# Moving one index instruction, the expert register loads and the routing steps in a mixture-of-experts kernel

## The chip, the cores and the metric

The kernel runs on one core of a Trainium2 chip. The metric is the device time of one execution in microseconds. The kernel before took 509.22 us (median of three runs, 508.03 to 513.25).

## What is computed

The input is a float32 array of 2 x 1024 tokens of width 128. After a layer norm (`xn`) two branches read it, and the result is `x + recurrence(xn) + ffn(xn)`.

```python
# recurrence branch (a gated linear recurrence over the tokens of a sequence)
h_tilde, k = split(xn @ W + b)
h  = scan(a = sigmoid(-k), b = sigmoid(k) * g(h_tilde))     # written in logs in the reference
r1 = layernorm(xn + h) * gamma + beta
# attention + mixture of experts
c = rmsnorm(xn, g1) @ w_down                       # latent width 64
q, k = rope(split16(c @ wq)), rope(split16(c @ wk)); v = split16(c @ wv)   # 16 heads of 4
o = causal_softmax(q k^T / 2) v
x2 = xn + o @ w_up
t = rmsnorm(x2, g2); probs = softmax(t @ router_w)  # 8 experts
gate = the two largest probs, normalised
y  = sum over the two experts of gate * (silu(t @ w1[e]) * (t @ w3[e])) @ w2[e]   # 128 -> 256 -> 128
r2 = x2 + y
```

## The kernel before

**Order of work.** Every engine follows one list, `SCHEDULE`, which `plan()` (L103) makes by sorting events by a nominal time; each engine's block walks the list and issues its own part of each event. The nominal times only fix the order inside each engine's instruction stream. Each stream is executed strictly in that order, and a wait holds up everything behind it on its engine.

**Stages.** The 2048 tokens are four chunks of 512. First comes causal attention, in 16 units (four chunks by four groups of heads): `fill` computes scores for the row maxima (PE, then VectorE L825), `step` computes them again for the exponential (PE L1139, ScalarE L685), GpSimd masks the diagonal (L578), `pv` (L1157) multiplies by v. Unit 12 is the first unit of chunk 3, and units 12 to 15 are the last four. While chunk n+1 is in attention, chunk n passes `post`: `oTT`, `up`, `rms2`, `tT`, `router`, then 19 small `gate` steps on VectorE (one of them, number 2, an exponential on ScalarE) which pick two experts for each token.

**Routing.** The tokens are sorted by expert in two parts: part 0 is chunks 0 to 2, part 1 is chunk 3. For a part there are one PE event `pos`, 16 dependent VectorE steps `posd`, and then `disp`: GpSimd indirect DMAs (L616), 24 for part 0 and 8 for part 1, which scatter the rows to a DRAM array `slots`. When all of a part have landed, SyncE's `xsload` (L459 to L467) loads the slots back into SBUF (`xs`) in pieces. A row carries in column D a number from which the row of the result follows. One VectorE instruction for each part (L984) turns these numbers into the index array `yidx`; it waits for all pieces of its part.

**Experts.** There are 46 tiles of 128 slots, 31 of part 0 and 15 of part 1, each of one expert. Tile i passes `mT` (PE transpose, L1216), `mTe` (ScalarE, L702), `mU` (PE, gate and up product with the expert's weights, L1227), `mS` (ScalarE silu, L710), `mX` (VectorE product, L991), `mH` (PE transpose, L1237), `mHe` (VectorE copy, L997), `mD` (PE down product, L1247), `mY` (ScalarE scale into `ysb`, four buffers, L717) and `mP` (GpSimd indirect DMA to `y_rows`, L624). On PE the order is mH(i-1), mD(i-2), mT(i+1), mU(i). `mU` needs the expert's offset in a register: `value_load` (L1223) reads it from `eoff`. `mY` of tile i waits for the store of tile i-4. `yload` (SyncE L477) and `fin` (VectorE L1045, L1048, SyncE L482) fetch and add the results of a chunk; `yload` of chunks 0 to 2 waits until all 31 tiles of part 0 are stored, and VectorE has `fin` of chunk 0 between mHe(36) and mX(37).

**Recurrence.** It runs beside the tiles, one chunk at a time: `ak`, `ah` (PE L1257), tanh and sigmoids on ScalarE (L727 to L743), a product and a scan on VectorE (L1002, L1008, L1013), transposes `hT` (L1264), statistics `ystat` (VectorE L1025, L1028, GpSimd L630, L632), `yn` (VectorE L1033, GpSimd L637, L640) and `acc` (L1040).

**Where the index instruction stands.** L984 is issued at the event `xsload`, the same at which SyncE issues the loads. In VectorE's stream that is, for part 0, in unit 15 of the attention, with `oT` of unit 14, `pvout` and `oT` of unit 15 next. For part 1 it is between mX(24) and `acc` of chunk 2; behind `acc` come the first recurrence operation of chunk 3 (L1002), mHe(24) and mX(25).

## Time and profile before

| | |
|---|---|
| median of 3 runs | 509.22 us (508.03 to 513.25) |
| the profiled execution, its own time | 509.05 us |
| its span, first to last instruction | 507.3 us |
| busy PE, DVE, ACT, POOL | 398.7, 321.4, 259.8, 214.6 us |
| mean granted TensorE clock | 0.947 |

PE is TensorE's matmul side and PEld its weight loads, DVE is VectorE, ACT ScalarE, POOL GpSimd, SP SyncE. A row names the line of the kernel (L984), what is written and what is read (`yidx<-xs`). Attention lasts until about 361 us of the span; the expert tiles and the recurrence follow, the last tile's product is stored at 499.6 us, and the last result chunk is written after that. In the timeline a number in square brackets is the idle time of the engine before the row, with what ended it. A clock of 1.00 is full speed, 2.4 GHz, and 0.50 is half of it.

### The profile page before, as it was taken

The page shows a single profiled execution, that of the slowest core. Times are in us where ns is not written, and L with a number is a line of the kernel's source. Part 1 is how long each engine was busy: PE and PEld are TensorE (multiplying, and loading weights), DVE is VectorE, ACT ScalarE, POOL GpSimd, SP SyncE. Part 2 cuts the span into 40 slices and gives each one's busy share as a digit, 9 for nine tenths or more (in the row PEclk, how much of TensorE's full clock was granted, in tenths as well). Part 3 has the DMA queues.
Part 4 walks back from the last instruction along what each step waited for, and adds up shares of the span by engine and source line. Part 5 has one row for each costly group of instructions (what it writes and reads, how often), then busy time and mean ns, then how long its engine had stood idle before and what let it go on. Part 6 is the DMA issues. An engine that isn't in the chain of part 4 may idle for free.

```text
span 507.3 us, 7932 instructions
## 1 busy us (share of the span) xinstructions
PE 398.7 (79%) x2611; PEld 198.6 (39%) x2644; DVE 321.4 (63%) x641; ACT 259.8 (51%) x516; POOL 214.6 (42%) x312
## 2 busy tenths in 40 slices
PE   3474979899888988897798998977689779449890
PEld 1243444334434342554343433212256446235450
DVE  1848549887877957576998799600264776146451
ACT  2121835566466656764455666656535654414440
POOL 6514262222631314354123306781166367816652
PEclk9978989999999999999999999989987998959996
DMA  3052193000001000010000000116000001130432
GB/s 103 0 193 119 42 186 58 1 1 0 2 0 43 2 0 1 12 32 2 1 2 1 0 1 23 53 42 175 1 16 16 21 20 47 33 88 13 127 103 62
DMA packets 27030, 20.82 MB, mean 41 GB/s; under 512 B 3209, under 2 KB 25805, under 8 KB 26864
## 3 DMA queue, kind: packets, MB, share of 16 engines
q1 hardware_dynamic: 23248, 15.83, 12.0%
q0 software_dynamic: 2496, 4.24, 2.6%
q8 instruction: 23, 0.38, 0.3%
q10 hardware_dynamic: 1248, 0.26, 0.3%
q14 instruction: 15, 0.12, 0.1%
HBM read 9.87 MB, written 9.25 MB: 38 GB/s over the span
## 4 chain that ended last, share of the span: by engine, by line
PE 43%; DVE 20%; POOL 12%; ACT 11%; issue 8%; DMA 4%; SPq 0%; ACTq 0%; POOLq 0%; another core or an unknown queue 0%; DVEq 0%
PE pv L1157 10%; DVE negm L825 9%; PE s L1139 7%; ACT P L685 5%; PE s L1227 5%; POOL slots L616 4%; PE s L1113 4%; ACT qkT L665 2%; PE s L1110 2%; POOL y_rows L624 2%; PE pv L1247 2%; PE misc L1081 2%; PE s L1237 2%; PE s L1115 2%; POOL P L578 1%
## 5 line engine op out<-in xcount | busy, mean ns | idle before, releaser
L685 ACT ACTIVATE P<-s 128x512 f32<-128x512 f32 (+1 forms) x304 | 165.9, 574 | 106.0 <-PE s L1139 99.6
L825 DVE TENSOR_REDUCE negm<-s 128x1 f32<-128x640 f32 (+6 forms) x176 | 176.9, 1024 | 52.1 <-PE s L1115 50.5
L1139 PE MATMUL s<-q2T,kpad_words 128*128 128x512 bf16 (+3 forms) x367 | 102.3, 329 | 8.1 <-ACT P L685 5.2
L578 POOL TENSOR_SCALAR_AFFINE_SELECT P<-P 128x512 f32<-128x512 f32 x64 | 41.0, 642 | 120.4 <-ACT P L685 120.2
L1157 PE MATMUL pv<-P,vaug 128*32 128x512 f32 (+3 forms) x768 | 83.5, 507 | 8.4 <-POOL P L578 8.2
L1113 PE MATMUL s<-kpad_words,qkT 128*128 128x128 bf16 (+3 forms) x254 | 70.2, 310 | 6.6 <-DVE negm L825 5.0
L624 POOL DMA_INDIRECT y_rows<-ysb,yidx x46 | 48.6, 1056 | 52.5 <-ACT ysb L717 43.7
L1139 PEld LDWEIGHTS s<-q2T,kpad_words 128*128 128x128 bf16 x384 | 33.0, 99 | 74.5 <-ACT P L685 57.0
L1227 PE MATMUL s<-w_all,xT 128*128 x92 | 54.6, 678 | 5.1 <-DVE hid L991 2.3
L1115 PE MATMUL s<-msk,idh 128*128 128x128 bf16 x256 | 54.5, 226 | 1.0 <-DVE negm L825 0.9
L1110 PE MATMUL s<-kpad_words,qkT 128*128 128x512 bf16 x114 | 43.6, 382 | 11.0 <-DVE negm L825 9.9
L1237 PE MATMUL s<-idf,hid 128*128 128x128 f32 x92 | 19.4, 294 | 23.7 <-DVE hid L991 23.7
L616 POOL DMA_INDIRECT slots<-t_rows,idx x32 | 31.1, 972 | 10.0 <-issue 8.0
L1113 PEld LDWEIGHTS s<-kpad_words,qkT 128*128 128x128 bf16 x256 | 26.0, 102 | 23.3 <-issue 8.6
L997 DVE COPY hidT<-s 128x256 f32<-128x256 f32 x46 | 19.4, 421 | 24.4 <-PE s L1237 23.9
L717 ACT ACTIVATE ysb<-pv,xs 128x128 f32<-128x128 f32 x46 | 16.8, 365 | 32.1 <-PE pv L1247 31.5
L1115 PEld LDWEIGHTS s<-msk,idh 128*128 128x128 bf16 x256 | 26.0, 102 | 18.0 <-issue 0.9
L1237 PEld LDWEIGHTS s<-idf,hid 128*128 128x128 f32 x92 | 12.6, 150 | 51.8 <-DVE hid L991 37.6
L1247 PE MATMUL pv<-w_all,hidT 128*128 x184 | 30.7, 293 | 1.9 <-ACT ysb L717 1.9
L710 ACT ACTIVATE sl<-s 128x256 f32<-128x256 f32 x46 | 17.6, 382 | 26.1 <-PE s L1227 26.1
L1247 PEld LDWEIGHTS pv<-w_all,hidT 128*128 128x128 f32 x184 | 26.4, 205 | 4.0 <-issue 4.0
L1157 PEld LDWEIGHTS pv<-P,vaug 128*32 128x32 f32 x768 | 15.5, 108 | 27.7 <-issue 17.8
(190 smaller groups left out, 491.7 us busy)
## 6 DMA issues: line engine op xcount, KB each, us to landing
w_all<-in_w_experts SPq DMA_DIRECT2D x1, 3072.0 KB, 10.5
kpad_words<-qkT SPq DMA_DIRECT2D x16, 128.0 KB, 2.4
yg<-y_rows SPq DMA_DIRECT2D x8, 256.0 KB, 3.2
slots<-zrow SPq DMA_DIRECT2D x1, 2015.0 KB, 12.1
xs<-slots SPq DMA_DIRECT2D x3, 585.0 KB, 6.8
xin<-in_x SPq DMA_DIRECT2D x4, 256.0 KB, 4.6
out<-yg SPq DMA_DIRECT2D x4, 256.0 KB, 2.2
slots<-zrow SPq DMA_DIRECT2D x1, 975.0 KB, 16.6
```

The costliest lines, as they stand in the source:

```text
L578: pool.affine_select(out=tri, in_=tri, compare_op=ALU.is_ge, fill=0.0, base=0, pattern=[[0, GH], [1, 128]], channel_multiplier=-1).then_in ...
L616: pool.indirect_dma_start(slots[p], bass.IndirectOffsetOnAxis(ap=idx[p][:, c, tile:tile + 1], axis=0), t_rows[:, tile, c, :], None).then_i ...
L624: pool.indirect_dma_start(y_rows, bass.IndirectOffsetOnAxis(ap=yidx[p][:, li:li + 1], axis=0), ysb[:, i % YBUFS, :], None, bounds_check=2 ...
L685: act.activation(P[:, quad % 2, heads[0]:heads[-1] + 1, 0:w], s2[s % 2][:, 0:w * len(heads)].rearrange("p (j q) -> p j q", q=w), ACT.Exp, ...
L825: dve.tensor_reduce(negm[:, u % 2, t, heads[0]:heads[-1] + 1], src, axis=AX.X, op=ALU.max, negate=True).then_inc(s1_free, 1)
L1110: pe.matmul(s1[f % 2][:, base:base + CHUNK], q, kpad[KPART[n - 1]][:, GH * g + j, :], start=True, stop=True)
L1113: pe.matmul(s1[f % 2][:, base:base + own], q, kpad[KPART[n]][:, GH * g + j, 0:own], start=True, stop=False)
L1115: last = pe.matmul(s1[f % 2][:, base + own - 128:base + own], idh[:, :], msk[:, :], start=False, stop=True)
L1139: last = pe.matmul(s2[s % 2][:, w * i:w * (i + 1)], part[:, GH * g + j, 128 * (kt % TILES):128 * (kt % TILES + 1)], q2T[:, u % 2, CHUNK - ...
L1157: last = pe.matmul(pv[32 * j:32 * (j + 1), CHUNK - w:CHUNK], vaug[:, TILES * (n - n % 2) + kt, col:col + 32], P[:, quad % 2, j, 0:w], star ...
L1227: pe.matmul(hb[i % 3], xT[:, i % 3, :], w_all[:, bass.ds(expert[i], 2 * FF)], start=True, stop=True)\
L1247: last = pe.matmul(yp, hidT[:, i % 3, f, :], w_all[:, bass.ds(expert[i] + (2 * FF + 128 * f), 128)], start=(f == 0), stop=(f == 1))
```

## The change

Four groups of edits. The nominal times below only decide the order in each stream.

1. L984 moves from the event `xsload` to a new event `yidx`, 3.0 after the nominal time of its part's first tile. In VectorE's stream this is behind mHe(0) for part 0 and behind mHe(31) for part 1. SyncE's loads stay at `xsload`.
2. The register load for tile i+1 is issued behind the up product of tile i; only tile 0's is still ahead of its own product.
3. The steps of chunk 2's post and part 0's routing get smaller distances. The first dispatch of part 0 stands 8 nominal units earlier. The 24 dispatches stood from the last masks of unit 13 to the second quarter of unit 15's steps; now four of them stand ahead of unit 13's first mask, four among its masks and those of `m` of unit 14, and the last ones among unit 14's masks.
4. The same for chunk 3 and part 1: `oTT`, `up` and `rms2` come about one tile earlier, `tT` and `router` one to two, the gate steps start ahead of mHe(5) and not ahead of mHe(7) and follow at 0.4 in place of 0.65, the `posd` steps at 0.4 in place of 0.55. The last step that the dispatches wait for (`posd` 12) stands ahead of mHe(12) and not ahead of mHe(18). The eight dispatches of part 1 follow each other at 0.5 in place of 1.2. GpSimd's stream was: mP(16), disp 0, disp 1, mP(17), disp 2, mP(18), disp 3, disp 4, ystat 2, mP(19), disp 5, yn 2, mP(20), disp 6, mP(21), disp 7; it becomes: mP(10), disp 0 to 3, mP(11), ystat 1, disp 4 to 6, yn 1, mP(12), disp 7, mP(13). SyncE's `xsload` of part 1 moves forward with them.

```diff
 POST_LAGS = [[2.3, 4.6, 7.37, 9.55, 11.61, 1.6], [2.3, 4.6, 7.37, 9.55, 11.61, 1.6],
-             [2.3, 4.6, 7.37, 9.55, 11.61, 0.6]]
-DISPATCH = [[1.0, 0.6, 8.0, 1.25], [0.6, 0.55, 8.0, 1.2]]
+             [1.4, 2.8, 5.2, 7.2, 9.0, 0.45]]
+DISPATCH = [[0.8, 0.4, 5.6, 1.25], [0.6, 0.4, 4.4, 0.5]]
...
-LAST_POST_AT = 6.03
-LAST_LAGS = [1.28, 2.56, 6.4, 7.4, 9.21, 0.65]
+LAST_POST_AT = 4.5
+LAST_LAGS = [1.28, 2.56, 5.4, 6.6, 8.0, 0.4]
...
+YIDX_AT = 3.0
...
     for p, chunks in enumerate(PARTS):
+        add(at + MOE_AT + TILE_US * sum(STILES[:p]) + YIDX_AT, "yidx", p)
...
-                elif event == "xsload":
+                elif event == "yidx":
                     p, = at
                     for k in range(len(PIECES[p])):
...
+            def fetch(i):
+                p, li = SLOT_TILES[i]
+                if li == 0:
+                    pe.wait_ge(moe_loaded, 16)
+                    pe.wait_ge(pos_steps, POS_STEPS * (p + 1))
+                expert[i] = pe.value_load(eoff[p][0:1, li:li + 1], min_val=0, max_val=EW * (EXPERTS - 1))
...
                 elif event == "mU":
                     i, = at
                     p, li = SLOT_TILES[i]
-                    if li == 0:
-                        pe.wait_ge(moe_loaded, 16)
-                        pe.wait_ge(pos_steps, POS_STEPS * (p + 1))
-                    expert[i] = pe.value_load(eoff[p][0:1, li:li + 1], min_val=0, max_val=EW * (EXPERTS - 1))
+                    if i == 0:
+                        fetch(0)
                     pe.wait_ge(xt_ready, i + 1)
                     if i >= 3:
                         pe.wait_ge(hid_done, i - 2)
                     pe.matmul(hb[i % 3], xT[:, i % 3, :], w_all[:, bass.ds(expert[i], 2 * FF)], start=True, stop=True)\
                         .then_inc(h_full, 1)
+                    if i + 1 < len(SLOT_TILES):
+                        fetch(i + 1)
```

## Rows read from the trace of the kernel before

**Rows 1.** Waits, whole run: engine, line, waited for: us in total, times, longest.

```profile
DVE yidx L984 <- DMA xs<-slots: 29.1, 2, 14.6
PEld s L1227 <- issue: 11.8, 26, 1.0
```

**Rows 2.** Timeline from 434 to 452 us: start, duration, engine, line.

```profile
438.14 0.72 ACT L737 ACTIVATE rec<-rec,bcols 128x512 f32<-128x512 f32 x1
...
443.28 1.54 SPq L467 DMA_DIRECT2D xs<-slots  x3
...
449.26 0.17 DVE L984 TENSOR_SCALAR yidx<-xs 128x15 uint32<-128x15 f32 x1 [14.46 <-DMA xs<-slots]
...
449.98 0.74 DVE L1002 SCALAR_TENSOR_TENSOR rec<-s,bcols,rec 128x512 f32<-128x512 f32 x1
...
451.44 0.69 PE L1237 MATMUL s<-idf,hid 128*128 128x128 f32 x2 [12.64 <-DVE hid L991]
```

**Rows 3.** Timeline, end of attention, VectorE.

```profile
361.50 0.69 DVE L830 COPY pvs<-pv 128x512 f32<-128x512 f32 x1 [5.81 <-PE pv L1157]
```

**Rows 4.** Windows: PE, PEld, DVE, ACT, POOL busy (instructions), clock, DMA share, GB/s.

```profile
298.00:304.00 6.00, 6.00 (x38) 1.94 (x37) 5.90 (x12) 4.32 (x8) 0.58 (x1) 1.00 0.00 0
328.00:334.00 6.00, 2.68 (x18) 0.91 (x18) 0.00 (x0) 3.19 (x7) 5.14 (x10) 1.00 0.10 33
390.00:410.00 20.00, 16.83 (x76) 9.17 (x74) 14.66 (x51) 13.28 (x32) 8.36 (x10) 1.00 0.07 22
451.40:457.50 6.10, 6.06 (x18) 4.15 (x19) 3.39 (x6) 1.63 (x5) 1.60 (x2) 0.52 0.01 4
```

**Rows 5.** Timeline, up products of tiles 25, 27, 36 and 37.

```profile
435.27 1.03 PE L1227 MATMUL s<-w_all,xT 128*128 x2
...
452.99 1.93 PE L1227 MATMUL s<-w_all,xT 128*128 x2
...
472.21 1.12 PE L1227 MATMUL s<-w_all,xT 128*128 x2
...
474.02 1.12 PE L1227 MATMUL s<-w_all,xT 128*128 x2
```

**Rows 6.** Line L1223, the register loads: ns min/median/max, first and last start.

```profile
L1223 PEldq TENSOR_LOAD <-eoff x46: 296/301/567, 349.6 to 490.7; - x46
L1223 PEldq FUSED_REGOPS  x46: 151/151/165, 350.2 to 491.3; - x46
```

**Rows 7.** Chain of waits, 470 to 478 us: start, us, what.

```profile
470.78 2.11 DMA y_rows<-ysb,yidx
473.03 0.36 SPq L477
473.43 3.41 DMA yg<-y_rows
```

**Rows 8.** Timeline, tiles' scaled results mY(10) and mY(16), GpSimd's and VectorE's recurrence work.

```profile
402.26 0.37 ACT L717 ACTIVATE ysb<-pv,xs 128x128 f32<-128x128 f32 x1 [1.27 <-PE pv L1247]
...
407.21 1.04 POOL L632 TENSOR_TENSOR yrs<-yrs,half 128x4 f32<-128x4 f32 x1
...
409.55 1.26 POOL L637 TENSOR_TENSOR rec<-rec,gam 128x512 f32<-128x512 f32 x1 [1.29 <-DVE rec L1033]
...
419.07 0.37 ACT L717 ACTIVATE ysb<-pv,xs 128x128 f32<-128x128 f32 x1
...
422.82 0.96 POOL L616 DMA_INDIRECT slots<-t_rows,idx  x1 [0.30 <-issue]
...
431.75 1.11 DVE L1033 TENSOR_SCALAR rec<-rec,ymv,yrs 128x128 f32<-128x128 f32 x4 [2.54 <-POOL yrs L632]
```

**Rows 9.** Timeline, three routing steps on VectorE.

```profile
396.60 0.42 DVE L892 TENSOR_TENSOR eq<-pr 128x256 f32<-128x256 f32 x1
...
409.84 0.99 DVE L942 TENSOR_TENSOR cnt<-A 128x8 f32<-128x8 f32 x1
...
418.32 0.22 DVE L963 TENSOR_REDUCE posw<-mk 128x8 f32<-128x64 f32 x1
```

## The prediction

> **What bounds the kernel now.** I read the waits first: the longest single ones are VectorE's on the loads of the routed rows, 29.1 us in two waits, the longest 14.6 [rows 1]. Both belong to the index instruction, so the question is what stood still behind each. The timeline answers. At the first, in attention's last unit, VectorE's next large job is a copy at 361.50 for which it is idle another 5.81 us [rows 3], so nobody missed VectorE and that wait costs nothing. At the second, VectorE is idle 14.46 us until 449.26, and TensorE is idle 12.64 us until 451.44, waiting for a product that VectorE has yet to make [rows 2]. That is the one big hole in the expert stage. Next I read the windows: while VectorE runs routing steps in attention it is busy 5.90 of 6 us, so it sets the pace there; a little later, with dispatches among the masks, GpSimd is busy 5.14 of 6 and TensorE only 2.68 [rows 4]. In the expert stage with routing steps, VectorE is busy 14.66 of 20 us [rows 4]. Behind the hole TensorE's granted clock is 0.52 for 6.10 us [rows 4], which is near the lower level, 1.2 GHz. The chain of waits near the end shows the last sync point before the tail: the store of a late tile of part 0, lasting 2.11 us from 470.78, then the load of the result rows until 476.84 [rows 7].
>
> All sums are against the profiled execution's own 509.05 us (span 507.3 and 1.75 around it). The median is 509.22, 0.17 more, so a result in its terms is 0.17 higher.
>
> **Part 1, the index instruction.** For part 0 it moves behind mHe(0), when its rows have long landed: 0 gained, since the wait was covered by VectorE's idleness [rows 3]; 0 lost, since mP(0), the first to need it, comes later still. For part 1 the wait of 14.46 us goes, but not all is gain. Behind it stands the recurrence operation L1002, which needs ScalarE's L737, done at 438.14 + 0.72 = 438.86. So VectorE would have stopped there anyway. L1002 ran at 449.98 [rows 2]; it can run at 438.86, and mHe(24), mX(25) and TensorE's mH(25) follow at the same distances. Gain 449.98 - 438.86 = 11.1 us. Ends: 12.6 if TensorE's whole idle time goes, 8.6 if a wait like the 2.54 us on GpSimd's recurrence step [rows 8] falls in its place. What is late next: tile 31, which needs the rows of part 1. They were issued from 443.28 and the index instruction could run at 449.26 [rows 2]. Tile 36's product is at 472.21 at a pace of 1.81 a tile [rows 5], so tile 31's is at about 463, and after an advance of 11 at 452. Even the old loads would just be in time; the earlier dispatches make that safe.
>
> **The clock behind the hole.** Tile 27's up product took 1.93 us against 1.03 and 1.12 elsewhere [rows 5]. At full speed the 6.06 us of TensorE work in the window at 0.52 would be about 3.2, so 2.9 is the most that can come back; VectorE's 3.39 us of work there [rows 4] and a scan stand beside it. The remaining hole, from 438.8 to about 440.3, is 1.5 us and not 12.6. I take -1.5, ends 0 and -2.9.
>
> **Part 2, the register loads.** One costs 0.30 us and 0.15 for the offset [rows 6], 0.45 together, in TensorE's instruction stream between mT and mU. The weight loads of mU were idle on issue 11.8 us in 26 cases [rows 1], again 0.45 each, but a transpose of 0.27 runs meanwhile, and the product that followed a wait shows 1.12 and not 1.03 [rows 5]: about 0.2 a tile at most shows on TensorE, of which I count 0.1. Behind mU the load runs under a product of over 1 us. Who gains: tiles 24 to 30 and 37 to 45, 15 or 16 of them, 1.5 us. Tiles 31 to 36 gain nothing: VectorE's `fin` of chunk 0 stands behind mHe(36), and its rows land when the chain over GpSimd says [rows 7]. Tiles 7 to 23 wait for VectorE mostly, 0.5. Sum -2.0; ends 0 and -9.2 (46 times 0.2).
>
> **Part 3, chunk 2's routing in attention.** The work is the same; VectorE, at 5.90 of 6 [rows 4], does the 35 steps before some fills instead of after. The fills it owes are then late by what the steps took early, and the total up to unit 15 is equal. The dispatches move off unit 14 and 15, where TensorE was at 2.68 of 6 [rows 4], to the masks of unit 13 and 14. Eight dispatches at 0.96 + 0.30 [rows 8] are 10.1 us in the second half of unit 13, so masks wait there. One collision is traded for another, and dependent steps side by side add a little. I take +0.5; ends -2 (a third of the 6 us window that GpSimd filled) and +4 (three of the eight dispatches exposed). The loads of part 0 come earlier, gain 0: tile 0 is bound to its place among the last unit's steps.
>
> **Part 4, chunk 3's routing among the tiles.** Two terms. First, 4 gate steps and 13 position steps now precede mHe(12): 17 times 0.22 [rows 9] is 3.7 us more VectorE work ahead of it. VectorE has 5.3 us in 20 unused there [rows 4], in gaps between waits, so I let half be hidden: +2.0, ends 0 and +3.7. Second, the burst on GpSimd. Between mP(10) and mP(12) stand seven dispatches (7 x 1.26 = 8.8), mP(11) (1.3), the statistics (1.3) and the two products of the recurrence (2.5) [rows 8]: 13.9, and at the first dispatch GpSimd waits for step 12, which VectorE does about a tile later than mD(10): 1.7. mY(16) needs mP(12) stored, for the four buffers. From mY(10): 0.5 + 1.3 for mP(10), 13.9 + 1.7, 0.4 of gaps, 2.1 for the store [rows 7], 19.9 us. It took 419.07 - 402.26 = 16.8 [rows 8]. So +3.1. In return GpSimd has no dispatches from tile 16 on, where VectorE waited 2.54 us for its step behind them [rows 8]: -2.5. Together +0.6; ends -2.5 and +5. SyncE has nothing queued behind the earlier load of part 1 that it could hold up.
>
> Here a rule bears on the denser steps. A routing step of 8 columns took 0.99 us while GpSimd multiplied a 128x512 tile (409.55 to 410.81), where others take 0.22; but a step with two such inputs kept to 0.42 at 396.60 [rows 8, 9], when GpSimd was at an indirect DMA. So the burst does not stretch them, and I count the collisions as even: two steps leave GpSimd's products of chunk 1, others may come under those of chunk 0. The Trainium skill, SBUF — State Buffer, "Who interferes with whom", says that a VectorE instruction with two SBUF inputs contends with a GpSimd instruction that reads SBUF, one blocking the other for its whole duration; by it the denser gate steps next to chunk 0's two products could lose up to 2.5 us and the sum would be some 0.8 worse.
>
> **Sum.** -11.1 - 1.5 - 2.0 + 0.5 + 2.0 + 0.6 = -11.5, so 497.5 us of the profiled time, 497.7 in terms of the median. I say 497.7.
>
> **Rivals.** (A) The burst and the denser steps cost their full ends: +4.4 and +1.7 on the sum, 503.8. For it: ScalarE has only four result buffers, and GpSimd's stream is strict. Against it: the tiles have less VectorE work just there. (B) The register load shows on every tile, 0.2 times 46 is 9.2 and not 2.0: 490.5. For it are the 26 waits on issue [rows 1]; against it, that VectorE and not TensorE sets the pace of tiles 3 to 24. (C) Slower than before. GpSimd stops at part 0's first dispatch for an index that the crowded VectorE delivers late, with unit 13's masks and then TensorE behind it, and the dispatches are fully exposed: 8 in unit 13 and 6 in unit 14, 14 x 1.26 = 17.6 us, giving 515. It decides only from about 16.6 us of exposed wait, where before the wait at that place was small and the masks have slack. (D) The wait goes but another takes its place: part 1's rows or the recurrence keep TensorE idle as long as before, about 508. Against it is L737's end at 438.86 [rows 2].
>
> **Numbers.** Forecast 0.56, A 0.20, B 0.14, C 0.04, D 0.06. The range 490 to 505 holds A and B and most of the forecast's own spread (493 to 502), and leaves out C, D and the outer ends. A run can tell about 1% (5.1 us), so faster is below 504.1: forecast, B and over half of A, 0.82. Same is the rest of A and D, 0.14; slower 0.04.
>
> **What would show it.** Of the changed kernel: VectorE's wait on the loads gone from the waits; TensorE idle about 1.5 us and not 12.6 at tile 25; a granted clock near 1.00 behind it; the rows of mU's weight loads without idle time on issue; mY(10) to mY(16) near 20 us with ScalarE waiting for a store; the attention's last pv within 2 us of 361. The prediction is wrong if attention ends over 4 us later, if ScalarE's wait for stores is over 5 us, or if tile 31 waits for its rows.

## The result, and the profile of the changed kernel

| | before | changed |
|---|---|---|
| median (lowest to highest), 12 runs each | 508.16 us (505.59 to 513.25) | 505.03 us (500.57 to 507.36) |
| ratio, 95% interval | | 0.9932 [0.9903, 0.9962] |
| profiled execution, its span | 509.05, 507.3 us | 504.78, 503.0 us |
| mean granted TensorE clock | 0.947 | 0.958 |

The forecast was 497.7 us, 490 to 505. The change gains 0.7%, which counts as "within 1%". The step that carried most of the forecast came true to a tenth of a microsecond in this trace; three terms beside it came out worse. Some runs of one and the same kernel take 1 to 2% longer than its others; the ratios and intervals below leave the longest of them out, the means take in every run. Lines of VectorE and GpSimd are two higher in the changed kernel (L984 is L986), on TensorE 9 to 11 higher (L1227 is L1236).

**The hole at tile 25.** The rows answer to [rows 2]: the timeline of VectorE, with start, duration and, in brackets, the idle time before.

```profile
443.90 0.41 DVE L993 TENSOR_TENSOR hid<-sl,s 128x256 f32<-128x256 f32 x1
...
448.38 0.75 DVE L1004 SCALAR_TENSOR_TENSOR rec<-s,bcols,rec 128x512 f32<-128x512 f32 x1 [2.43 <-ACT rec L739]
449.05 0.41 DVE L999 COPY hidT<-s 128x256 f32<-128x256 f32 x1
449.38 0.41 DVE L993 TENSOR_TENSOR hid<-sl,s 128x256 f32<-128x256 f32 x1
...
462.44 0.16 DVE L986 TENSOR_SCALAR yidx<-xs 128x15 uint32<-128x15 f32 x1
```

The product of tile 24 is at 443.90 and that of tile 25 at 449.38: 5.48 us, against 434.40 to 450.97 = 16.57 in the trace of before. The index instruction now runs at 462.44 and waits for nothing. TensorE's idle time there, on its own timeline:

```profile
449.85 0.44 PE L1248 MATMUL s<-idf,hid 128*128 128x128 f32 x2 [1.56 <-DVE hid L993]
```

It was 12.64 us. Windows (as [rows 4]) around tiles 3 to 6 and behind the hole:

```profile
376.00:390.00 14.00, 9.34 (x43) 6.89 (x42) 6.04 (x13) 2.99 (x9) 7.76 (x9) 0.74 0.04 14
...
451.40:457.50 6.10, 5.74 (x32) 3.50 (x31) 4.56 (x11) 2.93 (x10) 3.79 (x3) 1.00 0.05 15
```

The clock behind the hole is 1.00 where it was 0.52, and the next up products take 1.02 us, not 1.93 [rows 5]. In the earlier window it is 0.74, and 0.76 in the same window of before: lower than full speed in both.

**The waits** (engine, line, waited for: us in total, times, longest), as [rows 1]:

```profile
PEld s L1236 <- issue: 3.5, 8, 1.1
...
DVE lg L864 <- PE misc L1206: 7.7, 2, 7.4
...
DVE rec L1035 <- POOL yrs L634: 7.0, 3, 5.3
DVE xin L1042 <- POOL rec L642: 5.0, 3, 3.2
...
ACT ysb L719 <- DMA y_rows<-ysb,yidx: 1.0, 1, 1.0
```

VectorE's two waits on the loads are gone, and idle time on issue ahead of the up product's weights fell from 11.8 us in 26 cases to 3.5 in 8. New are VectorE's wait of 7.4 us for the router's product (`lg`, 1.2 before) and of 5.3 us for GpSimd's statistics step, where [rows 8] had 2.54. ScalarE hardly waits for stores.

**Where the time went.** I lay the two traces side by side at marks: the last attention copy (L832) and the products mX (L993) of some tiles. Durations between marks, us:

| stretch | before | changed | difference |
|---|---|---|---|
| start to last attention copy | 361.50 | 365.49 | +4.0 (1.0 of it before anything changed) |
| copy to mX(10) | 36.11 | 39.82 | +3.7 |
| mX(10) to mX(14) | 9.22 | 9.67 | +0.45 |
| mX(14) to mX(17) | 10.82 | 16.17 | +5.35 |
| mX(17) to mX(24) | 16.75 | 12.75 | -4.0 |
| mX(24) to mX(25) | 16.57 | 5.48 | -11.1 |
| mX(25) to mX(45) | 42.58 | 39.87 | -2.7 |
| mX(45) to the end | 13.75 | 13.75 | 0 |

The sum is -4.3 us, the difference of the spans. So the questions were: what do attention, mX(0) to mX(10) and mX(14) to mX(17) cost, and do the register loads give anything.

### The profile page after: what moved, and what is told of

Read it like the earlier page. It is cut to its first block, busy times and chain, and to the rows that moved or that the text cites. A ratio compares the mean times of both kernels' runs of the same rounds, so it can differ in the third digit from the quotient of the medians.

```text
span 503.0 us, 7932 instructions
## 1 busy us (share of the span) xinstructions
PE 396.6 (79%) x2611; PEld 199.4 (40%) x2644; DVE 319.7 (64%) x641; ACT 259.8 (52%) x516; POOL 216.4 (43%) x312
## 4 chain that ended last, share of the span: by engine, by line
PE 40%; DVE 21%; POOL 14%; ACT 10%; issue 10%; DMA 3%; ACTq 0%; SPq 0%; POOLq 0%; DVEq 0%; another core or an unknown queue 0%
PE pv L1168 9%; DVE negm L827 9%; PE s L1150 7%; ACT P L687 5%; POOL slots L618 5%; PE s L1124 4%; PE s L1236 3%; POOL y_rows L626 2%; PE s L1121 2%; ACT qkT L667 2%; PE misc L1092 2%; POOL P L580 2%; PE s L1126 2%; PE s L1248 2%; DMA yg<-y_rows 1%
## 5 line engine op out<-in xcount | busy, mean ns | idle before, releaser
L827 DVE TENSOR_REDUCE negm<-s 128x1 f32<-128x640 f32 (+6 forms) x176 | 176.7, 1024 | 56.2 <-PE s L1126 54.6
L1168 PE MATMUL pv<-P,vaug 128*32 128x512 f32 (+3 forms) x768 | 81.8, 498 | 11.0 <-POOL P L580 10.1
L580 POOL TENSOR_SCALAR_AFFINE_SELECT P<-P 128x512 f32<-128x512 f32 x64 | 40.9, 642 | 112.8 <-ACT P L687 112.8
L626 POOL DMA_INDIRECT y_rows<-ysb,yidx x46 | 49.9, 1085 | 27.9 <-ACT ysb L719 17.1
L1236 PE MATMUL s<-w_all,xT 128*128 x92 | 51.0, 638 | 1.1 <-ACT xT L704 1.1
L719 ACT ACTIVATE ysb<-pv,xs 128x128 f32<-128x128 f32 x46 | 16.8, 364 | 26.7 <-PE pv L1258 25.5
L832 DVE COPY pvs<-pv 128x512 f32<-128x512 f32 x16 | 10.9, 684 | 30.5 <-PE pv L1168 30.5
L999 DVE COPY hidT<-s 128x256 f32<-128x256 f32 x46 | 19.2, 418 | 16.1 <-PE s L1248 15.7
## 6 DMA issues: line engine op xcount, KB each, us to landing
slots<-zrow SPq DMA_DIRECT2D x1, 975.0 KB, 16.2
```

Of the source, the lines that this page charges most:

```text
L580: pool.affine_select(out=tri, in_=tri, compare_op=ALU.is_ge, fill=0.0, base=0, pattern=[[0, GH], [1, 128]], channel_multiplier=-1).then_in ...
L626: pool.indirect_dma_start(y_rows, bass.IndirectOffsetOnAxis(ap=yidx[p][:, li:li + 1], axis=0), ysb[:, i % YBUFS, :], None, bounds_check=2 ...
L827: dve.tensor_reduce(negm[:, u % 2, t, heads[0]:heads[-1] + 1], src, axis=AX.X, op=ALU.max, negate=True).then_inc(s1_free, 1)
L1168: last = pe.matmul(pv[32 * j:32 * (j + 1), CHUNK - w:CHUNK], vaug[:, TILES * (n - n % 2) + kt, col:col + 32], P[:, quad % 2, j, 0:w], star ...
L1236: pe.matmul(hb[i % 3], xT[:, i % 3, :], w_all[:, bass.ds(expert[i], 2 * FF)], start=True, stop=True)\
```

## The experiments

Each ratio is to the kernel before, on the same chip.

**1. The index move alone (e1, and again as e9).**

```
+YIDX_AT = 3.0
+        add(at + MOE_AT + TILE_US * sum(STILES[:p]) + YIDX_AT, "yidx", p)
-                elif event == "xsload":
+                elif event == "yidx":
```

> Kernel before with the index instruction at its new place and nothing else. Theory 1 (the hole is worth 11.1 us, and the rest of the change gave back the difference): the time falls by 10 to 13 us, ratio 0.975 to 0.980, VectorE's wait on the loads gone, mX(24) to mX(25) about 5.5 us in place of 16.6. Rival (the hole is refilled because the rows of part 1 land late when their loads stay at the old place): TensorE waits at tile 31's transpose, gain under 6 us, ratio above 0.988.

> The kernel before with the index instruction alone moved, the same as e1_index, as the anchor of this group. Theory: 0.973 of the kernel before, within 0.003; the stretch from mX(24) to mX(25) is 5.5 us and not 16.6, and all later stretches are a little shorter. Rival (e1's 0.9726 was partly chance, the hole alone is worth 11.1 us): 0.978.

e1: 495.11 us, 0.9726 [0.9671, 0.9781]; span 493.0. e9: 498.56 us, 0.9702 [0.9639, 0.9765]. The 13 runs of the two are 493.15 to 504.27 with a mean of 497.7, 11.7 us below the mean of before in these two groups (509.4); by the ratios it is 14 to 15 us. Below, where kernels are compared with this one, I use the mean of all runs less the mean of before in the same group. The stretch mX(24) to mX(25) is 5.50 us in e1:

```profile
437.46 0.75 DVE L1004 SCALAR_TENSOR_TENSOR rec<-s,bcols,rec 128x512 f32<-128x512 f32 x1 [1.19 <-ACT rec L739]
438.13 0.41 DVE L999 COPY hidT<-s 128x256 f32<-128x256 f32 x1
438.46 0.41 DVE L993 TENSOR_TENSOR hid<-sl,s 128x256 f32<-128x256 f32 x1
```

L1004 waits 1.19 us for ScalarE, the wait that the prediction named as next. That wait isn't the same in every trace: it is 4.12 us in e9 and 5.35 in e15, where the stretch is 8.18 and 8.15 us. Alone, this part is as good as the forecast for the whole change: everything else in the change costs more than it gives. A part of the spread goes with TensorE's clock. Windows of 379 to 390 us, first e1, then e9 in its profiled run of 504.27 us:

```profile
379.00:390.00 11.00, 8.71 (x45) 5.46 (x44) 5.90 (x25) 5.46 (x13) 9.91 (x11) 1.00 0.06 19
```

```profile
379.00:390.00 11.00, 8.83 (x43) 6.54 (x42) 5.40 (x20) 3.72 (x10) 9.21 (x12) 0.80 0.05 18
```

The code is the same, the clock is 1.00 in one and 0.80 in the other, and mX(5) to mX(7) takes 7.65 and 10.03 us. The trace of before (9.61 there) belongs to the second sort. So I give mX(0) to mX(24) of old routing as 68.1 us (e1, e11: clock 1.00; e10 has 68.5) or 70.7 to 71.2 (e9, e2, e3, before: clock 0.69 to 0.80), and compare a changed stretch with its own sort.

The kernels with new routing fall apart in the same way: mX(0) to mX(10) takes 37.5 to 38.1 us in four of them (changed, e5, e8, e16) and 34.5 in e4 and e7, which differ from the changed kernel only behind tile 10. The clock in this window is 0.96 in both and 0.57 to 0.81 in the four. At either clock the new routing is 3 to 4 us behind the old (31.2 and 33.9 to 34.4).

**2. The register loads alone, on top of the index move, and ahead for tiles 26 to 45 only (e2, e3, e10).** In e10 the last condition also has `26 <= i + 1`, and tiles 0 to 25 call `fetch(i)` ahead of their own product.

```
-                    expert[i] = pe.value_load(eoff[p][0:1, li:li + 1], min_val=0, max_val=EW * (EXPERTS - 1))
...
                         .then_inc(h_full, 1)
+                    if i + 1 < len(SLOT_TILES):
+                        fetch(i + 1)
```

> Kernel before with the register loads behind the up products and nothing else. Theory 1 (other engines set the pace of most tiles, the load was mostly under a transpose): 1 to 3 us less, ratio 0.994 to 0.998. Rival (0.2 us on each of 46 tiles): 7 to 9 us less, ratio 0.983 to 0.986.

> Both of these together, the routing of both parts at its old distances. Theory 1 (the moved routing steps cost what is missing): 12 to 15 us less than before, ratio 0.971 to 0.977, so 8 to 11 us faster than the full change. Rival (the moved routing costs nothing, the gain of the index instruction was over-estimated): as the full change, 0.993.

> e9 plus the register loads ahead of their tile for tiles 26 to 45 only; tiles 0 to 25 keep the load in front of their own up product. Theory (the load ahead of time gives a gain only where TensorE sets the pace, and on tiles 5 to 25 it becomes idle time with a lower granted clock): mX(25) to mX(45) 39.8 us as in e3 against 40.7 in e1, the earlier tiles as in e1, so about 1 us faster than e9 (0.998 of it). Rival 1 (the loss of e3 in front of tile 24 was an accident of that run and not of the loads): also 1 us faster, but then nothing tells it from loads on all tiles. Rival 2 (the loads gain nothing anywhere): equal to e9 within 0.5 us, tail 40.7.

e2: 507.59 us, 1.0004 [0.9959, 1.0048]. e3: 498.02 us, 0.9781 [0.9733, 0.9829], against 0.9726 and 0.9702 without the loads. e10: 498.14 us, 0.9771 [0.9715, 0.9826]. The loads gain nothing in the time. In the tail they save 0.85 us from mX(37) to mX(45) (14.41 in e3, 14.42 in e10, 15.26 in e1), but mX(36) to mX(37) takes 5.3 and 4.9 us against 3.3: VectorE reaches `fin` of chunk 0 earlier and then waits for its rows, in e3

```profile
467.33 0.69 DVE L1047 TENSOR_TENSOR yg<-yg 128x512 f32<-128x512 f32 x1 [2.20 <-DMA yg<-y_rows]
```

So mX(25) to mX(45) is 40.6 us in e10 and 40.7 in e1, as e10's second rival had it. In e3 it is 39.8, but there mX(24) to mX(25) is 7.1 and not 5.5. My theory for e10, that loads ahead lower the clock on the early tiles, isn't settled: e9 has the low clock there without them.

**3. Chunk 2's routing in attention (e5: the changed kernel without it; e11: the index move with it).** Both edits swap chunk 2's lags, and part 0's dispatches with them:

```
e5:
-             [1.4, 2.8, 5.2, 7.2, 9.0, 0.45]]
-DISPATCH = [[0.8, 0.4, 5.6, 1.25], [0.6, 0.4, 4.4, 0.5]]
+             [2.3, 4.6, 7.37, 9.55, 11.61, 0.6]]
+DISPATCH = [[1.0, 0.6, 8.0, 1.25], [0.6, 0.4, 4.4, 0.5]]
e11, beside the index move:
-             [2.3, 4.6, 7.37, 9.55, 11.61, 0.6]]
-DISPATCH = [[1.0, 0.6, 8.0, 1.25], [0.6, 0.55, 8.0, 1.2]]
+             [1.4, 2.8, 5.2, 7.2, 9.0, 0.45]]
+DISPATCH = [[0.8, 0.4, 5.6, 1.25], [0.6, 0.55, 8.0, 1.2]]
```

> The full change with chunk 2's post and part 0's routing at their old distances. Theory 1 (the denser steps and earlier dispatches cost in attention what the traces show, about 3 us): attention ends 3 us earlier, near 361.5 to 362.5 of the span and not 365.5; ratio to before about 0.987. Rival (the 3 us are chance between two executions): attention ends as in the full change, ratio 0.993.

> e9 plus chunk 2's routing closer in attention (with its dispatches), chunk 3's routing and the register loads as before. Theory (the new place costs about 3 us in units 13 and 14 and gives nothing back): the last pv copy 3 us later from the mark at 264 us than in e9, 101.8 against 98.8 us, and the time 3 us above e9, about 0.979. Rival (the tiles take it back, because part 0's rows are there earlier and the attention's last unit has fewer steps): the same last copy, but the time within 1 us of e9.

e5: 502.34 us, 0.9871 [0.9815, 0.9927], against 0.9932 with it. e11: 502.56 us, 0.9841 [0.9785, 0.9897]; its mean is 8.7 us below before's, 3.0 short of the index move alone (2.1 above e9, on the same chip). From the copy near 264 us to the last one, attention takes 98.1 to 99.1 us in ten of eleven traces with the old places (100.6 in the other, e9), and 101.1 to 102.5 in all seven with the new places (changed, e4, e6, e7, e8, e11, e12). So it costs 2 to 3 us, and nothing later gives it back: e11 runs 2.3 us behind e1 from the last copy to mX(45). Between the copies, before has 27.0, 24.2, 25.2 and 21.7 us and e11 28.8, 27.4, 23.1 and 21.8: 5.0 us are lost in the first two stretches and 2.0 come back in the third, from which the dispatches have gone. Windows of e11, then of before:

```profile
292.00:298.00 6.00, 3.65 (x24) 1.14 (x22) 5.86 (x15) 2.77 (x5) 0.00 (x0) 1.00 0.00 0
...
310.00:316.00 6.00, 4.17 (x37) 1.62 (x35) 2.40 (x4) 2.71 (x6) 5.16 (x9) 1.00 0.10 35
```

```profile
292.00:298.00 6.00, 5.48 (x36) 2.12 (x37) 5.79 (x16) 2.74 (x6) 0.00 (x0) 1.00 0.01 3
...
310.00:316.00 6.00, 5.60 (x49) 2.35 (x42) 5.35 (x7) 4.43 (x9) 5.00 (x7) 1.00 0.13 42
```

In the first window VectorE is full in both (5.86, 5.79), but in e11 it starts three row maxima (L827) and not four, and TensorE starves, 3.65 us of work in place of 5.48. In the second, GpSimd is about as busy in both (5.16, 5.00), with dispatches between the masks, but in e11 TensorE and VectorE both stand: TensorE waits 1.48 us for a mask (L580), VectorE 2.82 us for scores, and it does 2.40 us of work where it did 5.35. I take it that the fills it owed could not be paid back there because the masks came late from GpSimd; no run moves the steps or the dispatches alone, so the split between the two isn't shown.

**4. Where the dispatches of part 1 stand (e4, e7, e15) and whether the result buffers matter (e8).**

```
e4, from the changed kernel:
-DISPATCH = [[0.8, 0.4, 5.6, 1.25], [0.6, 0.4, 4.4, 0.5]]
+DISPATCH = [[0.8, 0.4, 5.6, 1.25], [0.6, 0.4, 4.4, 1.2]]
e7, from the changed kernel:
+DISPATCH = [[0.8, 0.4, 5.6, 1.25], [0.6, 0.4, 8.0, 0.5]]
e8, from the changed kernel:
-YBUFS = 4
+YBUFS = 8
e15, beside the index move:
-DISPATCH = [[1.0, 0.6, 8.0, 1.25], [0.6, 0.55, 8.0, 1.2]]
+DISPATCH = [[1.0, 0.6, 8.0, 1.25], [0.6, 0.55, 8.0, 0.5]]
```

> The full change, but part 1's dispatches again 1.2 apart: two and not four of them stand ahead of chunk 1's statistics step on GpSimd, one and not three between it and the two products of the recurrence. Theory 1 (VectorE stands still because GpSimd's step for the recurrence is queued behind dispatches): VectorE's wait for that step falls by two dispatches, 2.5 us, from 5.3 to about 2.8, and the wait for the products by up to 2.5; in all 2 to 5 us faster than the full change. Rival (the number of dispatches counts, or the four result buffers): no change beyond 1 us.

> The full change with the same burst of eight dispatches placed just behind chunk 1's statistics step and products on GpSimd (4 nominal units later). Theory 1 (order on GpSimd, VectorE waits for the recurrence step): VectorE's waits of 5.3 and 3.2 us go, 4 to 6 us faster than the full change. Rival, the step as the prediction had it (four result buffers, mY(16) waits for a store): seven dispatches still stand between mP(12) and mP(15), so the stall only moves to the tiles 16 to 19 and ScalarE waits for a store there; no faster than 1 us.

> The full change with eight result buffers in place of four (so the store of tile i-8 is waited for). Theory 1 (VectorE's wait for GpSimd's recurrence step holds the tiles): within 1 us of the full change, VectorE's wait of 5.3 us still there. Rival (the four buffers hold ScalarE during the burst): 3 us faster.

> The kernel before with the index instruction moved and the eight dispatches of part 1 every 0.5 in place of 1.2 of nominal time: they stand in a burst between mP(16) and mP(19), a few tiles later than in the changed kernel and apart from chunk 1's statistics and chunk 2's; all else as in the anchor. Theory (a burst costs when it stands in front of a statistics step that VectorE waits for, or lasts longer than the four result buffers allow; here only the second can happen, and 8 dispatches at 1.26 are 10 us against some 7 us of three tiles): ScalarE waits some 2 us once for a store, mX(14) to mX(24) 1 to 2 us longer than 27.7, the time 1 us above the anchor, 0.974. Rival (any burst costs what the changed kernel loses between tiles 14 and 17, 5 us): mX(14) to mX(24) 32 us or more, the time 0.98.

GpSimd's timeline in the changed kernel, in the stretch that lost 5.35 us:

```profile
413.16 0.96 POOL L618 DMA_INDIRECT slots<-t_rows,idx  x1 [1.00 <-DVE idx L969]
...
416.94 0.96 POOL L618 DMA_INDIRECT slots<-t_rows,idx  x1 [0.30 <-issue]
418.20 0.98 POOL L626 DMA_INDIRECT y_rows<-ysb,yidx  x1 [0.31 <-issue]
419.26 0.23 POOL L632 TENSOR_SCALAR yrs<-ymv 128x4 f32<-128x4 f32 x1
419.58 1.04 POOL L634 TENSOR_TENSOR yrs<-yrs,half 128x4 f32<-128x4 f32 x1
420.82 1.15 POOL L618 DMA_INDIRECT slots<-t_rows,idx  x1 [0.20 <-issue]
```

And VectorE's, with its idle time:

```profile
420.65 1.33 DVE L1035 TENSOR_SCALAR rec<-rec,ymv,yrs 128x128 f32<-128x128 f32 x4 [5.26 <-POOL yrs L634]
...
427.19 0.69 DVE L1042 TENSOR_TENSOR xin<-xin,rec 128x512 f32<-128x512 f32 x1 [3.22 <-POOL rec L642]
```

Four dispatches and a store stand in front of the statistics of chunk 1, then three more in front of the two products of `yn`. VectorE stands first in L1035 and then in L1042, with the copies and products of the next tiles queued behind it. e4 has two dispatches fewer in front: the waits are 2.74 and 0.99, and the time is 501.58 us, 0.9886 [0.982, 0.9953]. e7 has the burst behind `yn`: 0.85 and 0.85, and mX(14) to mX(17) takes 9.5 us in place of 16.2. Its time is 501.62 us, 0.9877 [0.9821, 0.9934]; now the buffers do bind. ScalarE's timeline in e7:

```profile
427.34 0.37 ACT L719 ACTIVATE ysb<-pv,xs 128x128 f32<-128x128 f32 x1 [2.95 <-DMA y_rows<-ysb,yidx]
...
432.40 0.37 ACT L719 ACTIVATE ysb<-pv,xs 128x128 f32<-128x128 f32 x1 [4.16 <-DMA y_rows<-ysb,yidx]
```

and mX(20) to mX(24) takes 13.3 us in place of 7.0. The order on GpSimd is shown by these waits, its price by the stretch mX(14) to mX(24): 28.9 us in the changed kernel, 27.9 in e4, 29.5 in e7, 27.6 in before. Most of what the burst takes at tiles 14 to 17 comes back by tile 24. In their traces, e4 and e7 are faster than the changed kernel mainly in front of tile 10 (34.5 and not 38.1 us), where their code is the same; so their times don't price the burst. e8: 502.15 us, 0.9884 [0.9825, 0.9943], but its two waits are 5.27 and 3.22 and mX(14) to mX(17) 16.4, all as with four buffers. Buffers were not the limit in the changed kernel; that e8's time is lower by 0.5% isn't explained, and the two intervals overlap. e15: 501.68 us, 0.9882 [0.9839, 0.9924]. I had put its burst where I thought no statistics stood behind it; they did:

```profile
432.07 1.11 DVE L1035 TENSOR_SCALAR rec<-rec,ymv,yrs 128x128 f32<-128x128 f32 x4 [6.31 <-POOL yrs L634]
```

mX(14) to mX(24) is 31.4 us in place of 27.7. That is close to the rival's figure (32), by a cause that the theory named and thought absent here: a burst costs through the first GpSimd result behind it that VectorE needs.

**5. Chunk 3's routing, whole and in pieces (e16, e13, e14, e12, e6).** e16 is the index move plus all of it; e13 only the front (oTT, up, rms2, tT, router); e14 only the denser gate steps; e12 and e6 are the changed kernel with the router later, and with the old places of the routing but the burst kept.

```
before and e1:
 LAST_POST_AT = 6.03
 LAST_LAGS = [1.28, 2.56, 6.4, 7.4, 9.21, 0.65]
 DISPATCH = [[1.0, 0.6, 8.0, 1.25], [0.6, 0.55, 8.0, 1.2]]
e16, beside the index move:
+LAST_POST_AT = 4.5
+LAST_LAGS = [1.28, 2.56, 5.4, 6.6, 8.0, 0.4]
+DISPATCH = [[1.0, 0.6, 8.0, 1.25], [0.6, 0.4, 4.4, 0.5]]
e13, beside the index move:
+LAST_POST_AT = 4.5
+LAST_LAGS = [1.28, 2.56, 5.4, 6.6, 10.74, 0.65]
e14, beside the index move:
+LAST_LAGS = [1.28, 2.56, 6.4, 7.4, 9.21, 0.4]
+DISPATCH = [[1.0, 0.6, 8.0, 1.25], [0.6, 0.55, 12.75, 1.2]]
e12, from the changed kernel:
-LAST_LAGS = [1.28, 2.56, 5.4, 6.6, 8.0, 0.4]
+LAST_LAGS = [1.28, 2.56, 6.4, 7.4, 8.4, 0.38]
e6, from the changed kernel:
-LAST_POST_AT = 4.5
-LAST_LAGS = [1.28, 2.56, 5.4, 6.6, 8.0, 0.4]
+LAST_POST_AT = 6.03
+LAST_LAGS = [1.28, 2.56, 6.4, 7.4, 9.21, 0.65]
```

> The kernel before with the index instruction moved and all of chunk 3's routing and its dispatches as in the change; chunk 2's routing and the register loads as before. Theory (this part is the largest of the losses): mX(0) to mX(10) 36 to 38 us, mX(14) to mX(17) 16 us, mX(0) to mX(24) 74 to 77 us against 68.1 in the anchor, the time 5 to 7 us above the anchor, about 0.984. Rival (it loses only together with the register loads, which take TensorE's clock down): mX(0) to mX(24) within 2 us of 68.1, the time 0.976 or less.

> The kernel before with the index instruction moved and only the front of chunk 3's routing closer: oTT, up, rms2, tT and router at the places that the change gives them, the gate steps, position steps and dispatches at their old places. The anchor is the index move alone (0.9702 and 0.9726 of before; its profile has mX(0) to mX(10) in 31.2 us and mX(0) to mX(24) in 68.1 us). Theory (the loss in front of mX(10) sits at the router, where VectorE waits 7.4 us for an input that runs through TensorE, VectorE, GpSimd and ScalarE): mX(0) to mX(10) 34 to 36 us, the time about 3 us above the anchor, 0.978. Rival (the wait at the router is only idle time that VectorE had anyway, the gate steps are the loss): mX(0) to mX(10) within 1 us of 31.2, the time as the anchor.

> The kernel before with the index instruction moved and chunk 3's gate steps every 0.4 in place of 0.65 of nominal time, so all of them before tile 9, with the position steps behind them at their old pitch and the dispatches at their old places; the front of the routing as before. Theory (17 gate and position steps of 0.22 us more in front of tile 12, half of them hidden): mX(0) to mX(12) 1 to 2 us longer than the 36.9 us of the anchor, given back later, when those steps are missing: mX(0) to mX(24) within 1 us of 68.1, the time within 1 us of the anchor, 0.972 to 0.974. Rival (the density itself is the loss of 5 to 8 us that the changed kernel shows in this stretch): mX(0) to mX(24) 72 us or more, the time 0.98.

> The changed kernel with tT and router of chunk 3 one tile later (behind up products 4 and 5, in place of 3 and 4); the gate steps keep their places but for the first few. Theory (VectorE's wait of 7.4 us at the router, for a transposed input that GpSimd's and ScalarE's statistics deliver late, is 2 to 4 us of lost time): this wait falls to under 4 us and mX(0) to mX(10) from 38.1 to about 35.5 us, the time 2 to 3 us below the changed kernel, about 0.988. Rival (the wait is in the statistics in front and only moves to another instruction; GpSimd's burst is untouched): mX(0) to mX(10) 38 us, the time as the changed kernel, 0.993.

> The full change with chunk 3's post and gate steps at their old places (position steps and dispatches follow them, so the burst comes two to three tiles later, behind chunk 1's statistics and products on GpSimd). Theory 1 (two costs in this part: router too close to its transposes, VectorE idle 7.4 us there, and the burst ahead of the recurrence step, 5.3 and 3.2 us): both go, 6 to 9 us faster than the full change. Rival (the routing work itself is what VectorE lacks time for): at most 2 us faster.

| | time, ratio | mX 0 to 10 | 10 to 14 | 14 to 17 | 17 to 24 | 0 to 24 |
|---|---|---|---|---|---|---|
| before | | 34.4 | 9.2 | 10.8 | 16.8 | 71.2 |
| e1, clock 1.00 | 0.9726 | 31.2 | 9.2 | 10.8 | 16.9 | 68.1 |
| e9, clock 0.80 | 0.9702 | 33.9 | 9.2 | 10.8 | 16.8 | 70.7 |
| e16, all of it | 502.61, 0.9919 [0.9887, 0.9951] | 37.5 | 9.7 | 16.4 | 13.1 | 76.6 |
| e13, front | 501.64, 0.9887 [0.9847, 0.9927] | 36.9 | 9.2 | 10.8 | 16.6 | 73.6 |
| e14, gates | 501.27, 0.9814 [0.9771, 0.9857] | 35.0 | 9.2 | 10.2 | 17.6 | 72.0 |
| e15, a burst | 501.68, 0.9882 [0.9839, 0.9924] | 31.2 | 9.2 | 10.8 | 20.6 | 71.9 |
| e12, router later | 505.17, 0.9913 [0.9877, 0.9949] | 37.4 | 9.5 | 16.8 | 12.7 | 76.5 |

This is the largest loss: e16 has 5.5 to 5.9 us more up to mX(24) than traces with the same low clock (before, e9) and 8.5 more than e1; its mean is 5.4 us below before's, 6.3 short of the index move alone. It is there without the register loads, so the rival of e16 falls. By pieces at the low clock: the front +2.6 (e13), the gates +0.8 (e14, 72.0 against 71.2, inside what the same code varies by), and the burst with what it gives back about +1.8 (16.4 - 10.8 = 5.6, less 16.8 - 13.1 = 3.7), and 0.4 in between. Each size rests on one trace, and the times don't add up in this way: against the index move alone e13 is 5.2 us worse, e14 3.9 and e15 5.1, each nearly as much as e16 with all three. e14's time, 0.9814, and its 72.0 us are the rival's figures (0.98, 72) and miss the theory's; the gates look cheap only beside traces with the same low clock, so their price isn't settled.

The front is the piece that I had not priced. VectorE in e13 (L851 is the sum of `up`, L856 the reduction of `rms2`):

```profile
371.74 0.69 DVE L851 TENSOR_TENSOR x<-misc,xn 128x512 f32<-128x512 f32 x1 [1.79 <-PE misc L1182]
...
373.00 1.09 DVE L1010 TENSOR_TENSOR rec<-rec 128x512 f32<-128x512 f32 x1
374.13 2.17 DVE L1015 TENSOR_TENSOR_SCAN rec<-rec 128x512 f32<-128x512 f32 x1
376.23 0.66 DVE L856 TENSOR_REDUCE rs<-tTf 128x4 f32<-128x512 f32 x1
...
379.12 0.41 DVE L993 TENSOR_TENSOR hid<-sl,s 128x256 f32<-128x256 f32 x1
387.01 0.19 DVE L864 COPY lg<-misc 128x32 f32<-128x32 f32 x1 [7.48 <-PE misc L1197]
```

The same in e1:

```profile
371.50 0.69 DVE L1010 TENSOR_TENSOR rec<-rec 128x512 f32<-128x512 f32 x1 [0.98 <-ACT rec L745]
372.23 1.23 DVE L1015 TENSOR_TENSOR_SCAN rec<-rec 128x512 f32<-128x512 f32 x1
374.33 0.69 DVE L851 TENSOR_TENSOR x<-misc,xn 128x512 f32<-128x512 f32 x1 [0.87 <-PE misc L1182]
...
376.19 0.69 DVE L856 TENSOR_REDUCE rs<-tTf 128x4 f32<-128x512 f32 x1 [0.51 <-POOL tTf L589]
...
379.00 0.41 DVE L993 TENSOR_TENSOR hid<-sl,s 128x256 f32<-128x256 f32 x1
...
383.41 0.42 DVE L999 COPY hidT<-s 128x256 f32<-128x256 f32 x1 [2.94 <-PE s L1239]
384.19 0.42 DVE L993 TENSOR_TENSOR hid<-sl,s 128x256 f32<-128x256 f32 x1 [0.35 <-ACT sl L712]
385.03 0.19 DVE L864 COPY lg<-misc 128x32 f32<-128x32 f32 x1 [0.42 <-PE misc L1197]
```

The router's input runs through four places in turn: GpSimd's squares (L589), VectorE's L856, small GpSimd steps (L593 first) and GpSimd's product `t_rows` (L605). GpSimd in e1, then in e13:

```profile
375.12 1.04 POOL L589 TENSOR_TENSOR tTf<-x 128x512 f32<-128x512 f32 x1 [0.84 <-DVE x L851]
...
381.39 2.05 POOL L605 TENSOR_TENSOR t_rows<-x,rs 128x512 f32<-128x512 f32 x2
```

```profile
372.51 1.04 POOL L589 TENSOR_TENSOR tTf<-x 128x512 f32<-128x512 f32 x1 [9.32 <-DVE x L851]
...
376.98 0.19 POOL L593 TENSOR_SCALAR rs<-rs 128x4 f32<-128x4 f32 x1 [1.75 <-DVE rs L856]
...
380.98 2.07 POOL L605 TENSOR_TENSOR t_rows<-x,rs 128x512 f32<-128x512 f32 x2
```

Attention's last copy is at 363.12 in e1 and at 363.82 in e13; I count from there. The squares start 3.3 us earlier in e13, but L856 only 0.7: in VectorE's stream the recurrence's product and scan now stand between L851 and L856, 1.09 and 2.17 us of work, and GpSimd waits 1.75 us for it. From there on the small steps and two stores of the tiles follow on GpSimd as in e1, and `t_rows` ends 1.1 us earlier (at 383.05 against 383.44 in the two timelines). No run puts L856 ahead of the scan, so what that would give isn't shown. On TensorE and VectorE the transpose and the router nevertheless stand a tile further ahead, so the work of that tile waits behind them: VectorE waits 7.48 us in one piece, TensorE 3.09 for `t_rows`. Some 2 us of the 7.48 go with the clock: from the end of `t_rows` to the copy L864 it is 3.96 us in e13, with a clock of 0.61 from 379 to 390 us, and 1.63 in e4, which has the new front at 0.96 and a wait of 5.16. In the changed kernel the waits are 7.38 and 3.09, on VectorE

```profile
388.93 0.19 DVE L864 COPY lg<-misc 128x32 f32<-128x32 f32 x1 [7.38 <-PE misc L1206]
```

and the router's result is 23.4 us behind the last copy where it was 22.7 (388.93 and 384.21): moved closer, it came later. e12 shows that moving the router alone doesn't mend it: the wait falls to 2.93, and one of 4.79 us appears at the copy of a tile (L999). e6: 508.04 us, 0.998 [0.9944, 1.0016]. With the front back in place mX(0) to mX(10) is 34.3 us, at a clock of 0.85, but the burst lands ahead of chunk 2's statistics, and VectorE waits 8.19 us for them.

## Why the prediction was wrong, by its steps

- **Part 1, -11.1: right.** 16.57 - 5.48 = 11.1 us in the changed kernel. The reasoning held too: the recurrence operation was next, waiting on ScalarE (2.43 us), and tile 31's rows were in time. That the size came out to a tenth is partly luck: with the same move the stretch is 5.5 us in some traces and 6.6 to 8.2 in others (e14, e6, e3, e13, e15, e9), with L1004 waiting up to 5.35 us for ScalarE. The move alone is 11.7 us below before by the means of all runs.
- **The clock behind the hole, -1.5: right in kind.** 0.52 became 1.00, and mX(25) to mX(31) takes 11.8 us where it took 14.0 (13.3 in e1, 11.8 in e9). The clock's own share of that isn't separated.
- **Part 2, -2.0: too much.** e2's ratio is 1.0004. The early tiles' share was none, and the 0.85 us won behind tile 37 went into the wait for the rows of `fin`. The prediction had that sync point, but let it stop the gain of tiles 31 to 36 only; it takes the gain of tiles 24 to 30 as well. Rival B is out.
- **Part 3, +0.5: too little, the sign right.** +2 to +3 (e11, e5), inside its ends. "The total up to unit 15 is equal" failed: of the 5.0 us lost in the first two stretches only 2.0 came back, and VectorE idled while dispatches stood between the masks.
- **Part 4, +2.6 together: the main error,** 5.5 to 5.9 by e16. (a) I counted the extra instructions in front of mHe(12) at 2.0; e14's trace gives about 0.8 for the denser gates at the low clock. (b) I priced no wait for the front of the routing, though the change puts `tT` and `router` ahead of a tile and makes their input hardly earlier, as it leaves VectorE's reduction L856 behind the recurrence's scan: +2.6 us in e13, the step that failed by most. (c) I sized the burst by the four result buffers, mY(10) to mY(16) 19.9 us. It is 22.5 in the changed kernel (410.05 to 432.57), and what lasts is VectorE's wait for the statistics step, 5.26 + 3.22 us, which the sum had only as work of GpSimd. The credit for later tiles was real, -3.7 and not -2.5, so the burst is about 1.8 net where the sum had 0.6.
- **The collisions.** The denser gate steps did meet GpSimd's products. VectorE in the changed kernel:

```profile
395.70 1.15 DVE L892 TENSOR_TENSOR gt<-pr 128x256 f32<-128x256 f32 x1
397.11 1.15 DVE L894 TENSOR_TENSOR eq<-pr 128x256 f32<-128x256 f32 x1
398.30 0.43 DVE L896 TENSOR_TENSOR eq<-eq,low 128x256 f32<-128x256 f32 x1
```

  That is 1.5 us for two steps, less the 0.8 that L942 had lost in before [rows 9], where I had counted the collisions as even. By the rule of the Trainium skill, SBUF — State Buffer, "Who interferes with whom", the sum was an estimated 0.8 worse, which I had left out of it; the trace agrees with the rule: 1.15 us beside GpSimd's products (395.29 to 396.57 and 396.65 to 397.98), 0.42 at 396.60 in before [rows 9], when no product ran.
- **Rivals.** A (503.8, chance 0.20) came nearest in time, through the burst, but its reason, the buffers, is not what e8 shows. C and D are out. The signs named as fatal did not fire: attention's end came 3.99 us later against a limit of 4, ScalarE waits 1.0 us for stores, tile 31 does not wait. Milder signs did not come true: attention's last copy was not within 2 us of 361, and mY(10) to mY(16) was 22.5 us and not near 20. None of them looked at VectorE's own waits on GpSimd.
- **The sum** from means of all runs, each against before in its own group: -11.7 (index) + 6.3 (chunk 3, e16) + 3.0 (attention, e11) + 0.6 (loads, e3) = -1.8, against -3.6 measured (means of 504.8 and 508.5). The 1.8 left is less than the spread of one code's runs, so this ledger is no finer than that. By the ratios it doesn't close: -14 to -15, then about +10, +6 and +3, which is +5 to +6. So the sizes of the terms are uncertain by some microseconds, while their signs and their order are the same either way.

The version to keep is the index move alone: 495.1 and 498.6 us in two groups of runs, below both kernels.

## What to carry to other kernels

Moving a waiting instruction behind work that doesn't need it paid what the next wait on its engine let through, 8 to 11 of 14.5 us here, and that wait could be read from the trace. Moving a producer-consumer chain closer pays only if its slowest link moves: go through the chain engine by engine, and ask at each link what stands in front of it in its stream (here the recurrence's scan in front of VectorE's reduction); otherwise only the waits move forward, with other work behind them. A burst of transfers in a strict stream is to be priced by the first result behind it that another engine waits for, before any buffer count.

## What the runs showed of the hardware

- Beyond the gate steps above, a VectorE product of two 128x512 inputs took 1.09 us and a scan 2.17 beside GpSimd's products of the same size (e13), where they took 0.69 and 1.23 in e1, with no such product beside them. GpSimd's own, L591, took 1.71 and not 1.28. The scan lost 0.94 us; they stood side by side only because the front of the routing had moved.
- The same code ran in spans of 491.4 to 502.5 us: the granted clock in one window of 11 us was 1.00 or 0.80, and the router's product took 1.06 or, in before, 1.87 us. Stretches of one profile differ by 3 us with this, and by 3.5 in kernels with the new routing (mX(0) to mX(10) 34.6 us in e4, 38.1 in the changed kernel, the same code up to there).
